# Expert layer of a fused attention and expert kernel: first-layer products as three fp32r products of split halves

### Which function is being tuned?

```python
logits = xf @ Wg
top_vals, top_idx = jax.lax.top_k(logits, TOP_K)
gate_score = jax.nn.softmax(top_vals, axis=-1)
one_hot = jax.nn.one_hot(top_idx, Wg.shape[1], dtype=xf.dtype)
comb = jnp.einsum('tke,tk->te', one_hot, gate_score) * alpha
out = jnp.zeros_like(xf)
for e in range(Wg.shape[1]):
    hdn = _layernorm(xf, ln_w[e], ln_b[e])
    a = jax.nn.gelu(hdn @ fc1_w[e] + fc1_b[e], approximate=True)   # first layer: 256 -> 1024
    y = a @ fc2_w[e] + fc2_b[e]                                    # second layer: 1024 -> 256
    out = out + y * comb[:, e:e + 1]
```

### What was edited?

The first layer's product of float32 weights and float32 rows becomes three products in the type fp32r: high half of the weights by high half of the rows, high by low, and low by high, all summed in the same bank. ScalarE makes the high half of the weights by a copy into fp32r, VectorE the low half by a subtraction, in four pieces for each block, during the block ahead; the rows are split on VectorE after they are scaled. The split halves are stored with the 128 columns of a step next to each other, where the raw weights of a step are read with a stride of 8 elements. The raw weights' buffer is free as soon as they are split, so the next load of it waits on the split instead of on the products. The second layer is left as it was.

```diff
@@ -1311,7 +1311,9 @@
         sem = lambda n: make(f"ex_{n}")
 
         rows = sb("rows", [P, 2, 2, D], F32)
-        t32 = sb("t32", [P, 2, KD, BLOCK], F32)
+        t32 = sb("t32", [P, KD, BLOCK], F32)
+        t_hi, t_lo = sb("t_hi", [P, 2, KD, BLOCK], F32R), sb("t_lo", [P, 2, KD, BLOCK], F32R)
+        w1_hi, w1_lo = sb("w1_hi", [P, 2, KD, NF, P], F32R), sb("w1_lo", [P, 2, KD, NF, P], F32R)
         a_sb = sb("a", [P, RING, BLOCK], F32)
         y_sb = sb("y", [P, 2, 2, D], F32)
         t_ps = ctx.enter_context(nc.psum_tensor("ex_t", [P, KD, BLOCK], F32))
@@ -1320,7 +1322,8 @@
 
         dve_step = sem("dve_step")
         scattered, rows_loaded = sem("scattered"), [sem(f"rows_loaded{i}") for i in range(2)]
-        turned, t32_ready = sem("turned"), sem("t32_ready")
+        turned, t32_ready, t_hi_ready, t_ready = sem("turned"), sem("t32_ready"), sem("t_hi_ready"), sem("t_ready")
+        w1_hi_ready, w1_ready = sem("w1_hi_ready"), sem("w1_ready")
         h_done, a_ready, o_done = sem("h_done"), sem("a_ready"), sem("o_done")
         y_ready, y_stored = sem("y_ready"), [sem(f"y_stored{i}") for i in range(2)]
         gathered = [sem(f"gathered{b}") for b in range(B)]
@@ -1354,7 +1357,7 @@
                 for j in range(NBLOCK):
                     if 2 <= j + 2 < E:
 
-                        sp.wait_ge(h_done, NF * (j + 1))
+                        sp.wait_ge(w1_ready, HALF * (j + 1))
                         g.load_w1(sp, j + 2)
                         sp.wait_ge(o_done, NF * (j + 1))
                         g.load_w2(sp, j + 2)
@@ -1373,7 +1376,7 @@
 
                     index = bass.IndirectOffsetOnAxis(ap=g.owner[:, j - E:j - E + 1], axis=0)
                     par = j % 2
-                    pool.wait_ge(h_done, NF * (j - 1))
+                    pool.wait_ge(w1_ready, HALF * (j - 1))
                     pool.indirect_dma_start(g.w1[:, par, :], None, g.w1_dram, index).then_inc(g.w1_fetched[par], 16)
                     pool.wait_ge(o_done, NF * (j - 1))
                     pool.indirect_dma_start(g.w2[:, par, :], None, g.w2_dram, index).then_inc(g.w2_fetched[par], 16)
@@ -1399,6 +1402,14 @@
 
             @block.scalar
             def _(act):
+                def split_w1(j, c):
+                    if c == 0:
+                        g.wait_w1(act, j)
+
+                        ge(act, h_done, NF * (j - 1))
+                    act.activation(w1_hi[:, j % 2, :, 2 * c:2 * c + 2, :], raw1[:, j % 2, :, 2 * c:2 * c + 2, :],
+                                   ACT.Copy).then_inc(w1_hi_ready, 1)
+
                 def gelu(j, s):
                     n = NF * j + s
                     act.wait_ge(h_done, n + 1)
@@ -1407,9 +1418,13 @@
                     act.activation(a_sb[:, n % RING, :], h_ps[n % 4][:, 0:BLOCK], ACT.Gelu_apprx_tanh,
                                    bias=g.b1(j, s)).then_inc(a_ready, 1)
 
+                for c in range(HALF):
+                    split_w1(0, c)
                 for j in range(NBLOCK):
                     for s in range(NF):
                         gelu(j, s)
+                        if j + 1 < NBLOCK and s % 2 == 1:
+                            split_w1(j + 1, s // 2)
                 load_table(act, m, ACT.Sqrt)
 
             @block.vector
@@ -1421,10 +1436,25 @@
                     dve.wait_ge(turned, j + 1)
                     g.wait_small(dve, j)
 
+                    ge(dve, t_ready, j)
+                    for k in range(KD):
+                        dve.tensor_scalar(t32[:, k, :], t_ps[:, k, :], g.ln_w(j, k), g.ln_b(j, k), ALU.mult, ALU.add) \
+                            .then_inc(t32_ready, 1)
+
+                def split_t(j):
+
+                    dve.wait_ge(t32_ready, KD * (j + 1))
                     ge(dve, h_done, NF * (j - 1))
-                    for k in range(KD):
-                        dve.tensor_scalar(t32[:, j % 2, k, :], t_ps[:, k, :], g.ln_w(j, k), g.ln_b(j, k), ALU.mult, ALU.add) \
-                            .then_inc(t32_ready, 1)
+                    dve.tensor_copy(t_hi[:, j % 2, :, :], t32[:, :, :]).then_inc(t_hi_ready, 1)
+                    dve.wait_ge(t_hi_ready, j + 1)
+                    dve.tensor_tensor(t_lo[:, j % 2, :, :], t32[:, :, :], as_f32(t_hi[:, j % 2, :, :]), ALU.subtract) \
+                        .then_inc(t_ready, 1)
+
+                def split_w1(j, c):
+
+                    dve.wait_ge(w1_hi_ready, HALF * j + c + 1)
+                    dve.tensor_tensor(w1_lo[:, j % 2, :, 2 * c:2 * c + 2, :], raw1[:, j % 2, :, 2 * c:2 * c + 2, :],
+                                      as_f32(w1_hi[:, j % 2, :, 2 * c:2 * c + 2, :]), ALU.subtract).then_inc(w1_ready, 1)
 
                 def take_y(j):
 
@@ -1434,12 +1464,19 @@
                     row = g.b2(j).rearrange("p (a d) -> p a d", a=1).to_broadcast([P, 2, D])
                     dve.tensor_tensor(y_sb[:, j % 2, :, :], y_ps[j % 2][:, :, :], row, ALU.add).then_inc(y_ready, 1)
 
+                for c in range(HALF):
+                    split_w1(0, c)
                 scale_t(0)
+                split_t(0)
                 for j in range(NBLOCK):
-                    if j + 1 < NBLOCK:
-                        scale_t(j + 1)
                     if j >= 1:
                         take_y(j - 1)
+                    for c in range(HALF):
+                        if j + 1 < NBLOCK:
+                            split_w1(j + 1, c)
+                            if c == 1:
+                                scale_t(j + 1)
+                                split_t(j + 1)
                 take_y(NBLOCK - 1)
                 for b in range(B):
                     dve.wait_ge(gathered[b], 16 * 2 * TPB)
@@ -1470,13 +1507,15 @@
                 def hidden(j, s):
                     n = NF * j + s
                     if s == 0:
-                        pe.wait_ge(t32_ready, KD * (j + 1))
-                        g.wait_w1(pe, j)
+                        pe.wait_ge(t_ready, j + 1)
+                    if s % 2 == 0:
+                        pe.wait_ge(w1_ready, HALF * j + s // 2 + 1)
 
                     ge(pe, a_ready, n - 3)
                     for k in range(KD):
-                        last = pe.matmul(h_ps[n % 4][:, 0:BLOCK], raw1[:, j % 2, k, s, :], t32[:, j % 2, k, :],
-                                         start=(k == 0), stop=(k == KD - 1))
+                        for i, (w, t) in enumerate(((w1_hi, t_hi), (w1_hi, t_lo), (w1_lo, t_hi))):
+                            last = pe.matmul(h_ps[n % 4][:, 0:BLOCK], w[:, j % 2, k, s, :], t[:, j % 2, k, :],
+                                             start=(k == 0 and i == 0), stop=(k == KD - 1 and i == 2))
                     last.then_inc(h_done, 1)
 
                 def output(j, s):
```

### What does the profiler show before the change?

One profiled execution on the slowest core, in us unless ns is written; L12 is line 12 of the kernel. 1 busy time (PEld: TensorE's weight loads), 2 busy tenths in 40 slices (PEclk: granted clock), 3 DMA queues, 4 the chain that ended last, 5 costly groups with the idle time before them and its releaser, 6 DMA issues. The chain is left out here.

```text
span 1635.7 us, 24987 instructions
## 1 busy us (share of the span) xinstructions
PE 1359.8 (83%) x8579; PEld 1116.3 (68%) x8579; DVE 919.2 (56%) x2631; ACT 722.8 (44%) x1900; POOL 452.1 (28%) x568
## 2 busy tenths in 40 slices
PE   5889999999964099999999606889989899996785
PEld 4667777777754088899999605667777677774464
DVE  4777777777774001011101055777777777786877
ACT  4556566566641022222222204545555555554753
POOL 2633232232221600011121253522212212222442
PEclk9999999999985599999999857989999999998798
DMA  6520000000011234545554222000000000002000
GB/s 137 143 93 1 14 1 2 1 2 1 2 70 54 103 128 143 203 174 178 190 185 172 83 83 88 17 1 2 1 1 1 1 1 1 2 1 59 1 26 26
DMA packets 60660, 97.78 MB, mean 60 GB/s; under 512 B 27037, under 2 KB 50490, under 8 KB 54554
## 3 DMA queue, kind: packets, MB, share of 16 engines
q1 hardware_dynamic: 48634, 53.62, 10.7%
q0 software_dynamic: 8112, 41.91, 7.4%
q10 hardware_dynamic: 3792, 0.67, 0.3%
HBM read 83.86 MB, written 19.45 MB: 63 GB/s over the span
## 5 line engine op out<-in xcount | busy, mean ns | idle before, releaser
L647 POOL TENSOR_TENSOR att_probs<-att_probs,att_rsum 128x384 f32<-128x384 f32 x320 | 215.8, 700 | 653.2 <-DVE att_rsum L874 653.2
L732 ACT ACTIVATE att_probs<-att_s,att_negmax 128x256 f32<-128x256 f32 (+3 forms) x512 | 263.6, 527 | 147.9 <-DVE att_negmax L869 147.4
L1407 ACT ACTIVATE ex_a<-ex_h,g_small 128x256 f32<-128x256 f32 x184 | 87.3, 474 | 324.4 <-PE ex_h L1478 324.4
L1426 DVE TENSOR_SCALAR ex_t<-ex_t,g_small 128x256 f32<-128x256 f32 x46 | 22.9, 539 | 349.6 <-DMA g_small<-small_rows,g_owner 202.6
L1069 PE MATMUL att_ring<-ident,att_probs 128*128 128x128 f32 x1280 | 182.7, 283 | 36.9 <-DVE att_pT L893 24.9
L1478 PE MATMUL ex_h<-ex_t,g_w 128*128 128x256 f32 x736 | 209.1, 408 | 1.1 <-DVE ex_t L1426 1.1
L1069 PEld LDWEIGHTS att_ring<-ident,att_probs 128*128 128x128 f32 x1280 | 137.9, 142 | 84.7 <-DVE att_pT L893 32.7
L1478 PEld LDWEIGHTS ex_h<-ex_t,g_w 128*128 128x128 f32 x736 | 190.5, 331 | 6.4 <-DVE ex_t L1426 1.5
L1491 PE MATMUL ex_y<-g_w,ex_a 128*128 128x256 f32 x736 | 188.5, 379 | 0.0
L744 ACT ACTIVATE att_pT<-att_ring 128x512 f32<-128x512 f32 (+1 forms) x192 | 100.1, 556 | 132.4 <-PE att_ring L1069 132.4
L1086 PE MATMUL att_z<-att_pT,att_v 128*64 128x256 f32 (+1 forms) x1536 | 154.3, 350 | 0.0
(11 more groups left out here) (292 smaller groups left out, 2694.8 us busy)
## 6 DMA issues: line engine op xcount, KB each, us to landing
g_w<-in_L_ffn_fc_w SPq DMA_DIRECT2D x16, 1024.0 KB, 5.3
ex_rows<-sent_rows SPq DMA_DIRECT2D x23, 256.0 KB, 2.9
made_rows<-ex_y SPq DMA_DIRECT2D x23, 256.0 KB, 2.1
x_sb<-in_x SPq DMA_DIRECT2D x4, 512.0 KB, 6.0
out<-x_sb SPq DMA_DIRECT2D x4, 512.0 KB, 2.9
sent_rows<-in_x SPq DMA_DIRECT2D x1, 1792.0 KB, 22.4
c_rows<-in_ctx SPq DMA_DIRECT2D x3, 512.0 KB, 5.3
g_small<-small_rows SPq DMA_DIRECT2D x8, 134.0 KB, 5.3
```

Of the source, the lines that this page charges most:

```text
L647: pool.tensor_tensor(prob_tile(j, h), prob_tile(j, h), rsum[:, j, h:h + 1].to_broadcast([P, width[j]]), ALU.mult).then_inc(pool_norm_ready, 1)
L732: act.activation(prob_tile(j, h), s_ps[i % 2][:, h, 0:width[j]], ACT.Exp, bias=negmax[:, j, h:h + 1], accum_out=sums[:, j, h:h + 1], scale ...
L1407: act.activation(a_sb[:, n % RING, :], h_ps[n % 4][:, 0:BLOCK], ACT.Gelu_apprx_tanh, bias=g.b1(j, s)).then_inc(a_ready, 1)
```

### What were the times without the change?

| what | value |
|---|---|
| median of three runs | 1637.39 us |
| profiled execution, its own time | 1637.59 us |
| its span in the trace | 1635.7 us |
| experts' products, first to last on TensorE | 571.6 to 928.2 us of the span |
| of 760 to 800 us: TensorE busy | 40.00 us, granted clock 1.00 |
| of 760 to 800 us: weight loads, VectorE, ScalarE, GpSimd | 37.68, 3.19, 10.44, 8.48 us |
| of 760 to 800 us: DMA share | 0.57, 193 GB/s |
| ScalarE gelu of one step, 128x256 | 474 ns, 184 of them |
| VectorE scaling of one half of a block, 128x256 | 539 ns, 46 of them |

### What happened to the run time?

The edit saved 1.5% of the run time.

The changed kernel takes 1613.32 us, the median of four runs (1607.97 to 1614.73). Beside it the kernel before took 1636.51 us. The ratio is 0.985, with an interval of 0.9832 to 0.9869: faster by 23 us, where a saving of 41 us was forecast. The time lies at the slow end of the forecast's range, which ended at 1613 us.

A forecast was written before the change was run, and what follows sets the result against it. TensorE was taken to bound the expert stage, never waiting once the first blocks are through. 46 us from shorter steps, less 3 us for waits and 2 us for the first split, saves 41 us: 1596 us, range 1586 to 1613.

The forecast's parts named there:

- The price of the products: First layer in the expert stage: six fp32r products take 0.70 us instead of 0.95, so a step falls to 1.56 us.
- the 46 us that the steps alone promised: Expert stage on TensorE: 184 steps, each shorter by 0.25 us, save 46 us before any added waits.
- the term for late rows and tables: Expert blocks: 3 us in all for the next block's rows being late in some blocks and late rows in the first blocks.
- The margin: Next block's rows: ready at about 12 us, wanted at 13 us, leaving 1 us that may break in some blocks.
- The first block: Start of the expert stage: splitting the first block's rows was to cost 2 us.
- hold up gelu: Rival on ScalarE: late first-layer weights cost 15 fetched blocks 4 us each, about 1656 us; no separate chance given.
- each change from fp32r back to float32: Milder loss on TensorE: up to 0.1 us at each of 184 changes, about 1615 us; no separate chance given.
- A bound that was wrong without harm: VectorE: six added passes over 128x512 per block, at most 0.68 us each, about 4 us in a block of about 13.

### Why was the prediction right in its direction and too high in its saving?

**The price of the products was right.** The prediction took the first layer's step from 0.95 to 0.70 us, by the spacing of fp32r products elsewhere in the kernel, and a whole step from 1.81 to 1.56 us. Measured is 1.58 us, with products 0.12 us apart, and an undisturbed block of 13.11 us where 13 us had been worked out. With rows and small tables issued a block earlier the new products took 1584.57 us, and the old ones with early rows, which left no block waiting, 1626.44 us: 41.9 us of saving, close to the 46 us that the steps alone promised.

The Trainium skill bears on this price in its page FP8 and Floating Point Precision, section TensorE Precision Notes: true FP32 takes four passes through the array, and the reduced form truncates what it reads. The trace agrees nearly with the factor: a float32 product of 256 columns took about 0.22 us for each of its two recorded instructions, about 0.43 us in all in the second layer, against 0.12 us for one fp32r product. Three fp32r products in place of one float32 product took 0.24 us off the 0.95 us that the first layer had in a step: a quarter, not three quarters.

**The step that failed is the term for late rows and tables.** The prediction priced all waits that the shorter block opens at 3 us. In the traces they took about 20 us more than in the kernel before, and this is where half the gain went:

- *Early blocks, 11 us and the main cause.* The rows of blocks 2 to 7 are issued only after the block two places earlier has left its second layer. From issue to turn it then took 5.4 to 5.9 us in the kernel before, and in the changed kernel 5.2 to 5.9 us at five of the six turns and 8.1 us at the last. Before, TensorE waited 0.84 to 1.35 us for them at a full clock; after, 1.30 to 4.24 us. Six blocks took 98.45 us before and 97.99 us after, so the faster products saved nothing there. Without the wait it is 90.52 us for the old products and 78.68 us for the new ones: the wait took 98.45 - 90.52 = 7.9 us before and 97.99 - 78.68 = 19.3 us after. These figures come of two runs: with the rows issued ahead of SyncE's wait as its one edit, the changed kernel took 1593.57 instead of 1613.32 us, and with the same edit the kernel before took 1626.44 us. The wait was old; the change made it longer. The steps between that turn and the end of the second layer are in the loop and became faster, the steps between the end of the second layer and the turn run while the rows are on their way and gain nothing. At full clock the loop went from 16.4 to 15.2 us a block, which is five shorter steps of 0.24 us. By an estimate from these numbers that would have saved 7 us over the six blocks; the fall of the clock, told next, took about 5 us of it back, and the late landing of the last rows 2.4 us.
- *Part of it is TensorE's clock, which the prediction did not have.* Behind waits of 1.82, 2.02, 2.05 and 4.24 us TensorE went on at 1.2 instead of 2.4 GHz for a while, with fp32r products 0.21 us apart instead of 0.12 us, and the granted clock of these blocks was 0.89 to 0.90; behind waits of 1.30 and 1.60 us, and of up to 1.35 us in the kernel before, it stayed 1.00. Beside its wait such a block took 14.8 to 15.0 us, where one at full clock took 13.4 us. Three such blocks lie between turn 3 and turn 6; the fourth, behind the wait of 4.24 us, is the one from turn 7 to turn 8. With 16 needless products in the wait the clock stayed 1.00 and those blocks took 15.2 to 15.3 us.
- *Late blocks, 8 us.* The prediction named this place: the small table lands, VectorE scales and splits, and about 1 us was to be left. The margin was not there, because the table's landing was priced as in the kernel before. It took 6.5 us from issue to scaling instead of 4.7 us in the block looked at, whose low half was done 13.7 us after the block's first product where 12 us was forecast, and the next block's first product started 0.7 us late. With the small table issued a block earlier, and the rows early, 14 blocks took 183.58 us; with early rows alone they took 190.95 us, in the changed kernel 191.65 us.
- *The first block, 1.2 us.* TensorE waited 2.27 us after the first turn for split rows, instead of 1.09 us for scaled ones. The prediction had 2 us.

The larger landing time fits what now shares the transfers: GpSimd issues a block's table and the next block's first-layer weights back to back behind the second-layer weights, where in the kernel before those first-layer weights went out 9.4 us behind the table. The Trainium skill says in DMA: Bandwidth & Descriptors, section Issuing engines are not separate DMA queues, that transfers started by different engines run on the same 16 DMA engines and interleave. The wait of 4.24 us, at the one turn where GpSimd's first fetch of weights and SyncE's last load of weights ran together and the rows took 8.1 us, fits too. Neither was isolated: how much of the extra 1.8 us of the table, and of the late rows at that turn, is contention stays open.

**The rivals.** That first-layer weights, wanted a block earlier, would hold up gelu did not happen: with early rows and an early table 14 blocks ran at 13.11 us with the same weights path. That each change from fp32r back to float32 would cost up to 0.1 us did not happen either: a step of 1.58 us leaves 0.02 us for all of it. The forecast gave about 1615 us for that loss; that the measured 1613.32 us lies near it is coincidence.

**A bound that was wrong without harm.** The prediction took a pass of VectorE over 128x512 as at most 0.68 us, from an addition on contiguous rows. The groups of the changed kernel (busy us, mean ns, then idle before):

```profile
L1410 ACT ACTIVATE ex_w_hi<-g_w 128x512 fp32r<-128x512 f32 x88 | 103.6, 1177 | 0.0
L1456 DVE TENSOR_TENSOR ex_w_lo<-g_w,ex_w_hi 128x512 fp32r<-128x512 f32 x88 | 96.9, 1116 | 71.4 <-ACT ex_w_hi L1410 70.2
L1450 DVE TENSOR_TENSOR ex_t_lo<-ex_t,ex_t_hi 128x512 fp32r<-128x512 f32 x23 | 15.9, 692 | 0.8
```

The same subtraction of the same size took 692 ns on the rows and 1116 ns on the raw weights, which it reads with a stride of 8 elements (32 bytes); the stride was not changed by itself in any run. The Trainium skill says in SBUF — State Buffer, section Door 1: The DMA port swizzle, that SBUF has 16-byte cachelines and that each access that crosses to a new line pays a penalty; the trace agrees in direction, with 424 ns more for the 512 elements. It cost no time that the runs show: with early rows and tables the blocks ran at 13.11 us with these splits in them.

### What carries over to other kernels?

When one engine's work is made shorter, list every transfer whose issue is tied to a later point of the same block: the time from its landing to its use shrinks, and what was hidden or nearly hidden becomes the pace. Price such a wait as a loop (issue, landing, use, and the work back to the next issue), and count which part of that loop the change makes shorter; here it was five steps of eight. And issue a load as soon as its buffer is free, not in the order in which a block's loads are written down: here moving the issue of the rows and of the small table forward by about a block was worth 29 us, although the table took as long to land as before the move.

### What was not expected of the hardware?

A wait of about 2 us on TensorE cost more than its own length. Behind the waits of 1.82 to 2.05 us the engine ran at half clock, and each such block lost about another 1.6 us; 16 products of no use in the wait made the block 1.4 to 1.8 us shorter.
